# Centring the first layer's projection on chip, in a four-layer graph network on eight cores

### Which function is being tuned?

```python
# x: (16, 512, 128); adj: (512, 512); every layer: x = x + layer(relu(layernorm(x)), adj)
def layer0(x, A, Wp, bp, a_src, a_dst, gat_g, gat_b, eps, W1, b1, mlp_g, mlp_b, W2, b2):
    h = x @ Wp + bp
    scores = leaky_relu(h @ a_src [:, None] + h @ a_dst [None, :], 0.2)
    scores = where(A <= 0, float_min, scores)
    h_gat = (softmax(scores) * A) @ h                    # "heads" in the kernel
    h_gat = relu(layernorm(h_gat) * gat_g + gat_b)       # mean and variance over the 128 features
    h_gin = (1 + eps) * h_gat + A @ h_gat
    z = relu(layernorm(h_gin @ W1 + b1) * mlp_g + mlp_b)
    return relu(z @ W2 + b2 + h_gat)
# layer1: a mix with softmax(picked edge weights); layer2: a three-term Chebyshev filter;
# layer3: pairwise attention. The diff changes only the order of their steps.
```

### Which lines change?

A GpSimd select makes `centre`, the identity minus 1/128 everywhere. TensorE multiplies the turned projection weight and the bias with it, into a PSUM bank, and VectorE copies the results to `w_p` and to row 0 of `bias`; `project` uses these. So the heads come out of TensorE with mean zero over the features. `heads_gain` becomes one product of the whole batch with the gain; it waits for the heads and no longer for the statistics. The untransposed `Wp` is not loaded (11 matrices, 2 of them in the first load). The order of steps on ScalarE, VectorE and TensorE is new from start to end; GpSimd's is as before.

```diff
-WPT, L3OT, WP, WZ, WO2, L1A, L1B, L2A, L2B, L2C, L3O, L3S = range(12)
-FIRST_MATRICES = 3
-ROWS, COLUMNS, BIASES, MATRICES = 4, 8, 5, 12
+WPT, L3OT, WZ, WO2, L1A, L1B, L2A, L2B, L2C, L3O, L3S = range(11)
+FIRST_MATRICES = 2
+ROWS, COLUMNS, BIASES, MATRICES = 4, 8, 5, 11
...
     "act": """
         s_root.0 s_root.1 x_apply.0 x_apply.1 x_turn.0 counts x_turn.1 scores.0 adj_high0 project.0
-        exp.0 scores.1 project.1 exp.1 adj_high1 heads_root.0 degrees edge_exp gat_out.0 recip_row
-        degree_root heads_root.1 gin.0 deg_row gat_out.1 root_row f_root.0 gin.1 edge_high mlp_apply.0
+        exp.0 scores.1 project.1 exp.1 adj_high1 heads_root.0 degrees degree_root gat_out.0 edge_exp
+        heads_root.1 recip_row gin.0 deg_row gat_out.1 f_root.0 root_row gin.1 edge_high mlp_apply.0
         att_0 mlp_turn.0 f_root.1 att_1 mlp_apply.1 att_2 m_root.0 mlp_turn.1 att_3 l1_apply.0 l1_high.0
         att_own m_root.1 off.0 l1_apply.1 l1_high.1 n_root.0 off.1 l2_apply.0 l2_high.0 l2_turn.0
-        u_high.0 n_root.1 l2_apply.1 l2_high.1 l2_scale_a.0 l2_scale_b.0 l2_turn.1 p_root.0 u_high.1
-        l3_apply.0 l2_scale_a.1 l2_scale_b.1 l3_turn.0 p_root.1 pair_rows_a.0 l3_apply.1 pair_rows_b.0
-        pair_cols.0 l3_turn.1 pair_exp_a.0 pair_rows_a.1 pair_rows_b.1 pair_cols.1 pair_exp_b.0
+        u_high.0 n_root.1 l2_apply.1 l2_high.1 l2_turn.1 l2_scale_a.0 l2_scale_b.0 u_high.1 p_root.0
+        l3_apply.0 l2_scale_a.1 l2_scale_b.1 l3_turn.0 p_root.1 pair_rows_a.0 l3_apply.1 pair_cols.0
+        pair_rows_b.0 l3_turn.1 pair_exp_a.0 pair_rows_a.1 pair_rows_b.1 pair_cols.1 pair_exp_b.0
         pair_exp_a.1 pair_exp_b.1 late_high.0 late_high.1""".split(),
     "dve": """
-        x_stats.0 own_share x_join.0 x_stats.1 own_eye x_join.1 s_root.0 score_weights x_shift.0
-        s_root.1 x_apply.0 x_shift.1 own_eye_low x_apply.1 pair_weights edges biases score_src.0
-        bias_low gat_mask count16 scores.0 row_starts column_counts negmax.0 row_ends pick late_0
-        negmax2.0 late_1 scores.1 score_src.1 weigh.0 recip.0 negmax.1 pick_ends negmax2.1 edge_args
-        late_2 edge_max recip2.0 late_4 heads_stats.0 edge_max2 heads_join.0 edge_negmax heads_var.0
-        weigh.1 heads_gain.0 heads_root.0 degree_recip heads_shift.0 heads_stats.1 recip.1 degree_high
-        heads_join.1 recip2.1 ordinal heads_gain.1 heads_var.1 degrees edge_sum degree_low degree_roots
-        heads_root.1 root_high late_rows root_low heads_shift.1 cap edge_sum2 late_share number
-        mlp_stats.0 edge_recip one_hot edge_recip2 mlp_join.0 edge_scale f_root.0 late_w_high late_w_low
+        x_stats.0 own_share x_join.0 x_stats.1 s_root.0 x_join.1 x_shift.0 own_eye x_apply.0 s_root.1
+        x_shift.1 score_weights x_apply.1 centre edges biases gat_mask bias_low score_src.0 count16
+        scores.0 pair_weights own_eye_low negmax.0 row_starts score_src.1 pick column_counts row_ends
+        negmax2.0 scores.1 weigh.0 negmax.1 pick_ends negmax2.1 edge_args late_0 recip.0 edge_max late_1
+        heads_stats.0 recip2.0 heads_join.0 late_2 heads_var.0 weigh.1 heads_gain.0 late_4 heads_root.0
+        edge_max2 degree_recip heads_shift.0 edge_negmax recip.1 degrees recip2.1 heads_stats.1
+        heads_gain.1 heads_join.1 degree_roots late_rows heads_var.1 degree_high root_high ordinal
+        degree_low late_share root_low heads_root.1 cap heads_shift.1 edge_sum number edge_sum2 one_hot
+        edge_recip mlp_stats.0 edge_recip2 mlp_join.0 edge_scale f_root.0 late_w_high late_w_low
         mlp_shift.0 late_diag edge_low mlp_stats.1 mlp_join.1 f_root.1 mlp_shift.1 mlp_out.0 l1_stats.0
         l1_join.0 att_2 m_root.0 l1_shift.0 att_3 l1_apply.0 att_own mlp_out.1 l1_low.0 l1_stats.1
-        l1_join.1 own.0 m_root.1 l1_shift.1 l1_apply.1 l1_out.0 l2_stats.0 l1_low.1 l2_join.0 own.1
-        n_root.0 l2_shift.0 l2_apply.0 l2_low.0 l1_out.1 l2_stats.1 lap.0 l2_join.1 n_root.1 u_low.0
-        l2_shift.1 late_none l2_apply.1 l2_low.1 l2_out_a.0 l3_stats_a.0 l2_out_b.0 l3_stats_b.0 lap.1
-        l3_join.0 pair_masks p_root.0 u_low.1 l3_apply.0 l3_shift.0 column_none late_mask l2_out_a.1
+        l1_join.1 own.0 m_root.1 l1_shift.1 late_none l1_apply.1 pair_masks l1_out.0 l2_stats.0 l1_low.1
+        l2_join.0 own.1 n_root.0 l2_shift.0 l2_apply.0 l2_low.0 l1_out.1 l2_stats.1 l2_join.1 lap.0
+        u_low.0 n_root.1 l2_shift.1 l2_apply.1 column_none late_mask l2_low.1 l2_out_a.0 l2_out_b.0
+        lap.1 l3_stats_a.0 l3_stats_b.0 l3_join.0 u_low.1 p_root.0 l3_shift.0 l3_apply.0 l2_out_a.1
         l3_stats_a.1 l2_out_b.1 l3_stats_b.1 l3_join.1 p_root.1 l3_shift.1 l3_apply.1 pair_mask_a.0
-        pair_late2.0 pair_max_a.0 pair_negmax_a.0 pair_mask_b.0 pair_max_b.0 pair_sum_a.0 pair_sum2_a.0
+        pair_late2.0 pair_max_a.0 pair_negmax_a.0 pair_mask_b.0 pair_sum_a.0 pair_max_b.0 pair_sum2_a.0
         pair_negmax_b.0 pair_recip_a.0 pair_mask_a.1 pair_late2.1 pair_scale_a.0 pair_max_a.1
-        pair_sum_b.0 pair_negmax_a.1 pair_mask_b.1 pair_sum2_b.0 pair_share.0 pair_max_b.1
-        pair_recip_b.0 pair_sum_a.1 pair_negmax_b.1 pair_sum2_a.1 pair_scale_b.0 pair_recip_a.1
-        pair_sum_b.1 pair_shares.0 pair_scale_a.1 late_feats.0 pair_sum2_b.1 pair_share.1 pair_recip_b.1
-        pair_shares.1 pair_scale_b.1 late_feats.1 late_low.0 l3_out_a.0 late_low.1 l3_out_b.0 l3_out_a.1
-        l3_out_b.1""".split(),
+        pair_sum_b.0 pair_share.0 pair_negmax_a.1 pair_sum2_b.0 pair_mask_b.1 pair_recip_b.0
+        pair_max_b.1 pair_sum_a.1 pair_shares.0 pair_negmax_b.1 pair_sum2_a.1 pair_scale_b.0
+        pair_recip_a.1 pair_sum_b.1 pair_scale_a.1 late_feats.0 pair_sum2_b.1 pair_share.1
+        pair_recip_b.1 pair_shares.1 pair_scale_b.1 late_feats.1 late_low.0 l3_out_a.0 late_low.1
+        l3_out_b.0 l3_out_a.1 l3_out_b.1""".split(),
     "pe": """
-        fill_0 score_weights warm_up pair_weights x_turn.0 fill_1 x_turn.1 score_cols.0 score_rows.0
-        fill_late_0 fill_late_1 fill_2 edge_starts project.0 fill_3 score_rows.1 project.1 fill_late_2
-        score_cols.1 fill_late_3 weigh.0 heads.0 picked weigh.1 heads.1 recip_row gin.0 deg_row root_row
-        mlp_in.0 gin.1 edge_turn mlp_base.0 mlp_in.1 att_0 mlp_turn.0 att_1 mlp_out.0 att_2 mlp_base.1
-        mlp_turn.1 att_3 mlp_out.1 l1_turn.0 own_spread off.0 l1_base.0 l1_out.0 l1_turn.1 off.1
-        l1_base.1 l1_out.1 l2_turn.0 lap.0 u_base.0 u.0 l2_base.0 l2_out.0 l2_turn.1 lap.1 u_base.1 u.1
-        l2_base.1 l2_out.1 l3_turn.0 pair_rows.0 pair_feats.0 pair_cols.0 l3_turn.1 l3_self.0
-        pair_rows.1 pair_cols.1 l3_self.1 pair_feats.1 l3_early_a.0 l3_early_b.0 l3_early_a.1 l3_late.0
-        l3_early_b.1 l3_late_low.0 l3_late.1 l3_late_low.1""".split(),
+        warm_up fill_0 fill_1 score_weights centre x_turn.0 pair_weights x_turn.1 score_cols.0
+        score_rows.0 fill_2 fill_3 project.0 edge_starts fill_late_0 score_cols.1 score_rows.1
+        fill_late_1 fill_late_2 fill_late_3 project.1 weigh.0 heads.0 picked weigh.1 heads.1 recip_row
+        gin.0 deg_row root_row mlp_in.0 gin.1 edge_turn mlp_base.0 mlp_in.1 att_0 mlp_turn.0 att_1
+        mlp_out.0 mlp_base.1 att_2 mlp_turn.1 att_3 mlp_out.1 l1_turn.0 own_spread off.0 l1_base.0
+        l1_out.0 l1_turn.1 off.1 l1_base.1 l1_out.1 l2_turn.0 lap.0 u_base.0 u.0 l2_base.0 l2_out.0
+        l2_turn.1 lap.1 u_base.1 u.1 l2_base.1 l2_out.1 l3_turn.0 pair_cols.0 pair_rows.0 pair_feats.0
+        l3_turn.1 l3_self.0 pair_rows.1 pair_cols.1 pair_feats.1 l3_self.1 l3_early_a.0 l3_early_b.0
+        l3_early_a.1 l3_late.0 l3_early_b.1 l3_late_low.0 l3_late.1 l3_late_low.1""".split(),
 }
...
+            pool.memset(most[:], 1.0 - 1.0 / P).then_inc(S["pool_chain"], 1)
...
+            chained += 1
+            pool.wait_ge(S["pool_chain"], chained)
+            pool.affine_select(out=centre[:], in_=most[:], pattern=[[-1, P]], compare_op=ALU.is_equal,
+                               fill=-1.0 / P, base=0, channel_multiplier=1)
...
+                elif name == "centre":
+
+                    dve.wait_ge(S["centred"], 1)
+                    dve.tensor_copy(w_p[:], bank_c[1][:, 0:P])
+                    dve.tensor_copy(bias[B_P:B_P + 1], bank_c[1][B_P:B_P + 1, P:2 * P]).then_inc(S["w_p"], 1)
                 elif name == "biases":
 
+                    dve.wait_ge(S["w_p"], 1)
                     dve.wait_ge(S["biases_loaded"], 16)
                     done(dve.tensor_scalar(bias_hl[0:BIASES], bias[0:BIASES], SPLIT, None, ALU.mult), "bias_high")
...
                 elif name == "heads_gain":
 
+                    dve.wait_ge(S["g_heads"], q + 1)
                     dve.wait_ge(S["rows_loaded"], 16)
-                    after(f"g_mv.{q}")
-                    for t in range(T):
-                        ins = dve.scalar_tensor_tensor(out=y["g"][:, q, t], in0=bank_a[q][:, t * P:(t + 1) * P],
-                                                       scalar=mv["g"][:, q, t, 0:1], in1=rows[:, R_GG],
```

(25 more changed lines are left out.)

### Where does the old version spend its time?

One profiled execution on the slowest core, in us unless ns is written; L12 is line 12 of the kernel. 1 busy time (PEld: TensorE's weight loads), 2 busy tenths in 40 slices (PEclk: granted clock), 3 DMA queues, 4 the chain that ended last, 5 costly groups with the idle time before them and its releaser, 6 DMA issues.

```text
span 102.0 us, 2270 instructions; the slowest of 8 cores (100.3 to 102.0 us)
## 1 busy us (share of the span) xinstructions
PE 93.9 (92%) x759; PEld 71.1 (70%) x759; DVE 81.1 (79%) x382; ACT 64.3 (63%) x171; POOL 18.1 (18%) x31
## 2 busy tenths in 40 slices
PE   3999979999999999998999999999999978789980
PEld 1357818778879867676756584859968966769970
DVE  1377489999999999995699969572777877989990
ACT  3135695999999948387997462903471273589410
POOL 7600000196025040400131500040013000000000
PEclk9999999999999999999999999999999999999999
DMA  1979994000000000000000000000000000000014
GB/s 44 273 127 193 314 318 174 8 0 3 0 0 6 0 0 3 0 0 6 0 0 0 0 0 0 6 0 3 0 0 0 6 0 0 0 0 0 6 59 150
DMA packets 2181, 4.34 MB, mean 43 GB/s; under 512 B 373, under 2 KB 1018, under 8 KB 2042
## 3 DMA queue, kind: packets, MB, share of 16 engines
q1 hardware_dynamic: 1882, 4.00, 13.9%
q10 hardware_dynamic: 288, 0.20, 0.8%
HBM read 3.68 MB, written 0.52 MB: 41 GB/s over the span
## 4 chain that ended last, share of the span: by engine, by line
PE 41%; DVE 27%; ACT 13%; DMA 10%; issue 4%; SPq 2%
DMA adj_n<-adj_rows 10%; PE bank L1241 8%; PE bank L1432 4%; PE bank L1258 4%; PE bank L1306 4%; PE bank L1384 4%; ACT s_e L486 3%; PE bank L1247 3%; PE bank L1248 3%; ACT s_e L480 3%; ACT att_t L431 2%; DVE g_pt L904 2%; PE bank L1263 2%; DVE s_t L943 2%; DVE g_y L928 2%
## 5 line engine op out<-in xcount | busy, mean ns | idle before, releaser
L1106 PE MATMUL bank<-ones 128*128 128x512 f16 x33 | 11.0, 479 | 2.3 <-POOL eps_col L313 1.6
L1106 PEld LDWEIGHTS bank<-ones 128*128 128x128 f16 x33 | 3.7, 122 | 7.2 <-issue 3.0
L342 POOL TENSOR_TENSOR adj_hl<-adj_t,adj_hl 128x1024 f16<-128x1024 f32 x2 | 4.3, 2145 | 21.2 <-ACT adj_hl L400 21.2
L1306 PE MATMUL bank<-s_h,g_pt 128*128 128x128 f32 x64 | 7.6, 277 | 0.0
L1306 PEld LDWEIGHTS bank<-s_h,g_pt 128*128 128x128 f32 x64 | 7.3, 192 | 0.2 <-DVE g_pt L904 0.2
L1241 PEld LDWEIGHTS bank<-w,s_e 128*128 128x128 f32 x48 | 6.1, 192 | 1.1 <-issue 0.5
L1241 PE MATMUL bank<-w,s_e 128*128 128x128 f32 x48 | 6.5, 279 | 0.1
L1247 PE MATMUL bank<-adj_hl,s_e 128*128 128x512 f16 x16 | 6.1, 381 | 0.0
L1248 PE MATMUL bank<-adj_hl,s_e 128*128 128x512 f16 x16 | 6.1, 379 | 0.0
L480 ACT ACTIVATE s_e<-s_t,s_s 128x512 f32<-128x512 f32 x8 | 5.1, 710 | 1.2 <-DVE s_s L887 1.2
L371 POOL TENSOR_TENSOR s_t<-s_e,deg_row 128x512 f32<-128x512 f32 x2 | 2.7, 1347 | 17.4 <-ACT s_e L514 17.4
(11 more groups left out here) (313 smaller groups left out, 273.8 us busy)
## 6 DMA issues: line engine op xcount, KB each, us to landing
adj_n<-adj_rows SPq DMA_DIRECT2D x4, 256.0 KB, 10.1
adj_t<-adj_cols SPq DMA_DIRECT2D x1, 1024.0 KB, 10.7
w<-weights SPq DMA_DIRECT2D x1, 576.0 KB, 11.7
x_all<-x SPq DMA_DIRECT2D x2, 256.0 KB, 3.8
out<-x_all SPq DMA_DIRECT2D x4, 128.0 KB, 2.2
rows<-vectors SPq DMA_DIRECT2D x1, 256.0 KB, 9.5
w<-weights ACTq DMA_DIRECT2D x1, 192.0 KB, 4.6
cols<-columns ACTq DMA_DIRECT2D x1, 4.0 KB, 3.5
```

What stands on the lines that cost most here:

```text
L1106: pe.matmul(b[:], ones16[:], ones16[:].unsqueeze(1).broadcast_to([P, T, P]), start=True, stop=True)
L1306: ins = pe.matmul(bank_a[q][:, t * P:(t + 1) * P], g_pt[:, q, j, t * P:(t + 1) * P], s_h1[:, q, j], start=(j == 0), stop=(j == T - 1))
```

### What were the times without the change?

| | |
|---|---|
| time, median of 2 runs | 103.77 us (103.51 to 104.03) |
| profiled execution, its own time | 104.0 us |
| its span, slowest core | 102.0 us (cores: 100.3 to 102.0) |
| PE busy | 93.9 us (92%) |
| DVE busy | 81.1 us (79%) |
| ACT busy | 64.3 us (63%) |
| POOL busy | 18.1 us (18%) |
| granted clock of TensorE | 1.00 (0.999 on one core) |
| chain that ended last | PE 41%, DVE 27%, ACT 13%, DMA 10% |

### What happened to the run time?

New time over old: 1.011, so slower.

| | before | after |
|---|---|---|
| time, median | 103.51 us (10 runs, 103.31 to 104.03) | 104.86 us (11 runs, 103.92 to 105.5) |
| ratio, after to before | | 1.011, 95% interval 1.0085 to 1.0136 |
| profiled execution, its own time | 104.0 us | 104.61 us |
| its spans, slowest and fastest core | 102.0 and 100.3 us | 102.4 and 100.0 us |
| DVE busy, slowest core | 81.1 us | 82.9 us |

The kernel became 1.1% slower, where 103.1 us had been forecast. The ratio leaves slow executions out and is an estimate of its own, here and in the experiments, so it is not the quotient of the two medians.

The account below looks back on a forecast made before the run. The prediction took the heads' norm, 27.6 to 46.3 us, to run almost wholly through VectorE. Savings of 0.35 (norm), 0.15 (load) and 0.15 (masks) make 0.65: 103.77 - 0.65 = 103.1 us, range 102.3 to 103.9.

Parts of the forecast that it names:

- 0.35 us off each batch's gain pass: First layer's heads' norm: one 128x512 product replaces four gain instructions a batch, saving about 0.35 us of VectorE each.
- half of the 0.7: First layer's heads' norm: of 0.7 us VectorE saving for both batches, half, 0.35 us, reaches the kernel's time.
- The statistics of batch 1: Heads' norm: they begin at 34.31, after TensorE ends that batch's heads; an earlier VectorE waits, partly filled with small work.
- The edge exponentials: Heads' norm, ScalarE: 1.7 us placed before batch 1's root guess, which then comes about when it does now, near 37.5.
- The centring's products on TensorE and its copies on VectorE: Start: two 128x128 products and two small copies before the fourth adjacency tile at 13.5 us, priced at nothing.
- The 0.15 us for a smaller first load: Start: first weight load loses 64 of 192 KB, adjacency may come 0.1 to 0.2 us earlier; 0.15 us counted.
- The 0.15 us for masks moved out of its entry: Last layer's entry: masks moved out of it save 0.15 us.
- The other side that the prediction named: Norm and next layer: exponentials delay batch 1's root 0.6 us, masks delay the second batch; 104.3 us, no separate chance given.

### Why was the prediction wrong?

**The main cause.** The change lost time because its new order of steps put a small addition, the row ends (128x4 numbers), and the negated maximum behind it under a 2.13 us subtraction of GpSimd. On five of eight cores, called held here, the addition took 2.02 us in place of 0.15, 1.93 us of it on the chain of the slowest core, and the exponentials of batch 0 waited 1.86 us. Two cores whose first scores began at 14.20 and 14.21 us began their last output at 99.58 (held) and 97.74 (free). With these two steps moved ahead of GpSimd the kernel took 103.43 us, against 103.40 for the kernel before beside it, and with GpSimd's subtraction held back instead and all else untouched 103.51; the changed kernel took 104.86 against 103.51. Both remedies, one on each engine, remove the whole loss, so this cause is shown.

**What VectorE saves in the norm.** The prediction took 0.35 us off each batch's gain pass and let half of the 0.7 through. That total came out: the gain pass of batch 0 went from 1.03 to 0.60 us on the chain, and the stretch from the heads' statistics to the edge weights from about 18.00 to 17.67 us on every core, held or free, which is 0.33. The way there was in part another, so the match is in part luck. The statistics of batch 1 were to wait for TensorE. On core 1 TensorE ended these heads at 34.98 (31.14 + 3.84), and the statistics began at 35.50 with no idle time before them: small steps kept VectorE busy. They began 7.18 us after those of batch 0, where it had been 6.74. The edge exponentials were to bring the root's guess of batch 1 to where it had been; it began 9.24 us after the first statistics in place of 9.38, and they held it at most 0.10 us (its variance was there at 37.46, the guess began at 37.56).

With the centring alone and the old order the stretch gave back less, 0.1 to 0.2 us. There the saved time brought the variance of batch 1 under a GpSimd instruction of 1.15 us, and a step of 0.16 us took 0.61 on the chain. The prediction did not see this trap either, and the new order avoids it.

**The step that failed.** The prediction went through the new order only in the norm, at the start, in ScalarE's list and at the entry of the last layer. The stretch between the scores and the heads was not gone through, and what GpSimd, whose list is unchanged, runs meanwhile was left out; the prediction put this cost at nothing. That is the step that failed, with about 1.8 us on a held core. The row ends had 1.57 us to spare before GpSimd (2.74 against 4.31 us after the first score) and were moved to 4.04 or 4.46, on both sides of its start at 4.32. Which side a core falls on was set by TensorE: on the five held cores VectorE waited 0.37 to 0.39 us for the score columns of batch 1, on the three free ones it did not.

The Trainium skill, SBUF — State Buffer, section "Who interferes with whom", says that a VectorE instruction with two SBUF inputs contends with a GpSimd instruction that reads SBUF, and that issue order decides who blocks. The trace agrees: the sum that began 0.14 us after GpSimd took 2.02 us, the same one begun 0.27 us ahead took 0.15, and the scores of core 3, with one of their two inputs in PSUM, ran under GpSimd at 0.68 us each.

**The start.** The centring's products on TensorE and its copies on VectorE were priced at nothing, because VectorE idled 1.19 us for the adjacency on core 1. In the kernel before, the chain waits for the adjacency on three cores of eight only (0, 1 and 4); on the others it runs through TensorE. With the centring alone in the old order the kernel took 103.71 us, 0.45% (0.15 to 0.75) slower than before, and on seven of its cores the two products stand on the chain with 0.55 us together, while VectorE's copies stand on none. So this step failed too: it read one core's idle time as every core's, and one engine's idle time as another's. What the products cost was not isolated by a run. The 0.15 us for a smaller first load can't be told apart from this: the mean first score came at 13.92 us after and 14.54 before, but these are single executions, and that of the kernel before was at the slow end of its runs.

**The last layer.** The 0.15 us for masks moved out of its entry did not come. From the edge weights to the turn of layer 3 passed 42.33 us before (core 2) and after (core 3), and the chain between holds no mask in either, so the masks had cost nothing. From there on the new order costs 0.16 us (11.26 in place of 11.10), and with layer 3's old order put back the 0.16 us were gone.

**The sum.** On cores that were not held: up to 0.35 us more between the first score and the heads' statistics (12.18 to 12.27, against 11.92 to 12.16), 0.33 less in the norm, 0.16 more at the end. From first score to last output core 1 took 83.37 us before (99.02 - 15.65), and the free core 3 took 83.53 after (97.74 - 14.21): even without the hold the gain of the norm is used up, which the kernel with the two steps moved shows on the clock, with a ratio of 1.0014 (0.9992 to 1.0036). The other side that the prediction named, the exponentials delaying the root of batch 1 by 0.6 us, was not what happened: they delayed it by at most 0.10.

### What carries over to other kernels?

When a change comes with a new order of steps, list for each engine what GpSimd runs at the same time, and keep VectorE steps with two SBUF inputs, however small, clear of its long instructions; a 0.15 us step that began 0.14 us behind GpSimd's took 2.02 us. Do this also when a step only gets shorter, as what stands behind it moves forward: with the centring alone this brought a hold of 0.61 us, with no change in the order. Compare cores that started alike within one trace: two groups of spans with the same code point to an order that is decided by chance. An idle time read on the slowest core prices added work on that core and that engine only, and another core may become the slowest.

### What was not expected of the hardware?

In these traces VectorE's hold lasts as long as GpSimd's instruction still runs. A step of 128x4 numbers that takes 0.15 or 0.16 us alone took 2.01 or 2.02 us on all five held cores, 0.50 to 0.62 with the centring alone in the old order, and 0.34 with the pair weights put back behind the weighing, and each ended within 0.03 us of GpSimd's instruction. The profile shows all of it as busy time of VectorE, with no wait and no releaser. In layer 2 of the changed kernel an addition of 128x256 that takes 0.41 us took 1.07 or 1.08 behind GpSimd's product on all eight cores, but the chain there runs through TensorE, and it cost nothing. What a core did was settled by 0.4 us of TensorE's progress, and the changed kernel's spans spread accordingly: in its fastest run, 103.92 us, no core was above 101.8 us, in all its others at least one was at 102.4 or more.
